# The order of blocks and tiles inside a group of the attention matmuls

## The edit

In the first 30 groups of a pass the two inner loops change places: the tile `t` of the group is now outside and the block `j` inside. The waits for the banks are made at the first tile. The last two groups of a pass stay as they are. The matmuls and their number are the same.

```diff
-                    for j in range(nb):
-                        if k and g == 0 and j < BANKS and j % 2 == 0:
-                            pe.wait_ge(bank_free, pairs_before(k - 1) + min(j // 2 + 1, len(pairs(k - 1))))
-                        for t in range(G):
+                    for t in range(G):
+                        for j in range(nb):
+                            if k and g == 0 and t == 0 and j < BANKS and j % 2 == 0:
+                                pe.wait_ge(bank_free, pairs_before(k - 1) + min(j // 2 + 1, len(pairs(k - 1))))
                             last = block_tile(k, g, t, j)
                     last.then_inc(slot_free, 1)
```

## The computation

```python
h_prime = (x @ weight.T).reshape(n, heads, f_out)
alpha_src = jnp.sum(h_prime * att_src, axis=-1)
alpha_dst = jnp.sum(h_prime * att_dst, axis=-1)
C = alpha_src[None, :, :] + alpha_dst[:, None, :]
adj_t = adj_matrix.T[..., None]
tau = adj_t * jnp.exp(jnp.maximum(0.2 * C, C))
tau_sum = jnp.sum(tau, axis=1, keepdims=True)
att_weights = tau / tau_sum
z = jnp.einsum('mnh,nhf->mhf', adj_t * att_weights, h_prime)
# ... z + bias, then layernorm(x + z)
```

## Baseline

| what | before |
|---|---|
| time, median of 3 runs | 1441.66 us |
| time of the profiled execution | 1441.86 us |
| its span in the profile | 1440.1 us |
| TensorE busy (matmul) | 1366.5 us, 95% |
| VectorE busy | 1365.4 us, 95% |
| ScalarE busy | 1367.4 us, 95% |
| mean granted TensorE clock | 0.988 |
| chain that ended last | PE 61%, ACT 34%, DVE 2% |

### Its profile

How to read it: one execution, slowest core, us unless ns; L and a number is a source line. 1 busy time by engine, 2 the same in 40 slices (tenths; PEclk the granted TensorE clock), 3 DMA queues, 4 the chain that set the end, 5 groups by cost and what they waited for, 6 DMA issues and landing times.

```text
span 1440.1 us, 59054 instructions
## 1 busy us (share of the span) xinstructions
PE 1366.5 (95%) x27532; PEld 1359.8 (94%) x27532; DVE 1365.4 (95%) x1700; ACT 1367.4 (95%) x1239; POOL 132.0 (9%) x136
## 2 busy tenths in 40 slices
PE   5777999999999999999999999999999999999996
PEld 5776989999999999999989999999999999999896
DVE  5999989989999999999999989999999999899996
ACT  3799999999999999999999999999999999899994
POOL 1100110100001100101000001000002000002000
PEclk9899999999999999999999999999999999999999
DMA  8993999538889358899267889277887175694200
GB/s 185 177 194 134 151 134 147 85 111 101 74 104 135 88 112 97 69 128 123 76 141 67 80 118 135 72 135 69 104 116 106 67 132 53 86 135 92 80 3 16
DMA packets 91069, 152.50 MB, mean 106 GB/s; under 512 B 3772, under 2 KB 78152, under 8 KB 90824
## 3 DMA queue, kind: packets, MB, share of 16 engines
q0 software_dynamic: 59136, 67.12, 52.7%
q1 hardware_dynamic: 31688, 81.61, 16.2%
HBM read 332.73 MB, written 17.31 MB: 243 GB/s over the span
## 4 chain that ended last, share of the span: by engine, by line
PE 61%; ACT 34%; DVE 2%; issue 2%; DMA 1%; SPq 0%; POOLq 0%; DVEq 0%; POOL 0%; ACTq 0%
PE psum L841 38%; ACT masks_raw L444 33%; PE psum L845 14%; PE psum L850 8%; ACT vals L430 1%; DVE masks_raw L514 1%; DVE masks_raw L639 0%; DMA drow<-first_dst_scores_dram 0%; PE psum L810 0%; DMA vals<-in_xT_dram 0%; DVE stage L661 0%; ACT stage L452 0%; DVE flat L597 0%; DVE bn L692 0%; DVE vals L609 0%
## 5 line engine op out<-in xcount | busy, mean ns | idle before, releaser
L841 PE MATMUL psum<-vals,masks_raw 128*128 128x132 f16 (+1 forms) x16384 | 1345.0, 214 | 49.2 <-DVE masks_raw L639 29.4
L444 ACT ACTIVATE masks_raw<-drow,s_steep 128x1280 fp8e4<-128x1280 f32 (+2 forms) x1139 | 1327.7, 1262 | 11.1 <-PE psum L850 8.8
L841 PEld LDWEIGHTS psum<-vals,masks_raw 128*128 128x128 fp8e4 x16384 | 1191.8, 97 | 52.3 <-issue 31.7
L845 PE MATMUL psum<-vals,adj 128*128 128x132 f16 x5376 | 957.4, 221 | 1.2 <-issue 1.2
L639 DVE TENSOR_TENSOR masks_raw<-masks_raw,adj 128x2560 uint16<-128x2560 uint16 (+2 forms) x448 | 612.7, 1368 | 13.7 <-issue 13.2
L514 DVE TENSOR_SCALAR masks_raw<-drow,s_neg 128x1280 fp8e4<-128x1280 f32 (+2 forms) x653 | 523.5, 828 | 18.1 <-PE psum L850 13.9
L845 PEld LDWEIGHTS psum<-vals,adj 128*128 128x128 fp8e4 x5376 | 516.8, 96 | 3.1 <-issue 3.1
L850 PE MATMUL psum<-vals,flat 128*128 128x66 f16 x3712 | 236.0, 192 | 0.4 <-issue 0.4
L850 PEld LDWEIGHTS psum<-vals,flat 128*128 128x128 fp8e4 x3712 | 226.5, 96 | 0.5 <-issue 0.5
L389 POOL DMA_DIRECT2D adj<-in_adj_dram x112 | 92.4, 828 | 1175.4 <-PE psum L850 910.9
L850 PE MATMUL psum<-vals,adj 128*128 128x66 f16 x1920 | 180.3, 192 | 1.0 <-issue 1.0
(11 more groups left out here) (60 smaller groups left out, 150.0 us busy)
## 6 DMA issues: line engine op xcount, KB each, us to landing
adj<-in_adj_dram POOLq DMA_DIRECT2D x80, 640.0 KB, 11.0
vals<-vals_dram SPq DMA_DIRECT2D x48, 792.0 KB, 5.0
drow<-dst_scores_dram SPq DMA_DIRECT2D x10, 1280.0 KB, 10.4
vals_dram<-vals SPq DMA_DIRECT2D x16, 792.0 KB, 6.1
adj<-in_adj_dram POOLq DMA_DIRECT2D x16, 512.0 KB, 8.2
adj<-in_adj_dram POOLq DMA_DIRECT2D x16, 384.0 KB, 24.4
vals<-in_xT_dram SPq DMA_DIRECT2D x8, 512.0 KB, 6.8
x_res<-in_x_dram SPq DMA_DIRECT2D x5, 640.0 KB, 10.2
```

What stands on the lines that cost most here:

```text
L444: last = nc.scalar.activation(masks[:, i % RING, h, t, 0:width(k)], d[:, h], ACT.Sigmoid, scale=STEEP, bias=s_steep[:, n, hh:hh + 1], satu ...
L841: nc.tensor.matmul(psum[:, bank, o:o + w], masks[:, i % RING, h, t, js], vals[:, n, h, 0:w], start=n == 0 and o == 0, stop=False, skip_gro ...
L845: return nc.tensor.matmul(o, adj8[:, n, js], vals[:, n, :, VA:VT], start=False, stop=n == NT - 1, skip_group_check=True)
```

## Timing with the edit

Change in run time: -0.4%.

| what | before | after |
|---|---|---|
| time, median of 6 runs | 1441.48 us (1440.75 to 1442.66) | 1435.57 us (1432.32 to 1439.39) |
| ratio of the times | | 0.996, 95% interval 0.9944 to 0.9975 |
| time of the profiled execution | 1441.86 us | 1439.39 us |
| its span | 1440.1 us | 1437.6 us |
| mean granted TensorE clock | 0.988 | 0.988 |

The change makes the kernel 5.9 us (0.4%) faster. The profiled execution of the changed kernel is the slowest of its six, so the two spans differ by 2.5 us only.

The account below looks back on a forecast made before the run. It took TensorE as the bound, ScalarE and VectorE close behind. No change in pace plus at most 1.2 us at pass starts, partly taken up by the ring of six slots, gave 1442.2 us, range 1438.8 to 1445.5 us.

Parts of the forecast that it names:

- the pace: Steps between tiles' matmuls: same block or next block both cost about 0.175 us, so no change expected.
- The start of a pass: TensorE's wait for the second pair of banks: 0.19 us in the pass examined, 1.2 us at most in all.
- What bounds it: Where the change acts: TensorE bounds, ScalarE and VectorE close behind, all three busy 95% of the span.
- The rival named: All 13 pass starts lose 1.05 us of lead, ending at about 1455 us; slower by over 0.2% had chance 0.15.
- the 6 starts that had waited: Pass starts where TensorE waited in the old kernel, 12.5 us together; 0.2 us more each, 1.2 us at most.

## Review

### Why the prediction was wrong

It said 1442.2 us, practically no change, in a range of 1438.8 to 1445.5 us, and gave "faster by over 0.2%" a chance of 0.12. Measured were 1435.57 us against 1441.48, 0.4% faster.

**What made the kernel faster.** The matmuls' moving side, the feature values of a source tile, changes less often. Block by block, TensorE went from the values of tile 0 to those of tile 1 and back for each block; tile by tile it does so once in a group. Three ordinary groups of twenty tile-blocks each took 10.50 us before and 10.43 us after. With the old order and the values of one tile for both tiles of a group they took 10.43 us, and the kernel 1433.54 us against 1440.08 of the kernel before, run beside it on the same chip (ratio 0.9955). With the new order and values that alternate from block to block they took 10.50 us, and the kernel 1440.32 us against 1440.26. Masks of one tile (1439.04 against 1440.08 us) and another PSUM bank for the second tile (1439.25 against 1440.08 us) changed nothing.

**The step that failed: the pace.** The prediction read two steps from the timeline of the old kernel, 521.42 to 521.59 us (same block, next tile) and 521.59 to 521.77 (next block), called both 0.175 us and said that the new order "only has more of the second step". It does not. The old order's step to the next block also goes back from tile 1 to tile 0; both of its steps change the values. The new order's usual step goes to the next block with the same values, and the old trace has no such row at all. Nor do both old steps cost the same: by the start times in nanoseconds the matmuls of tile 0 take 172.5 ns of an ordinary block and those of tile 1 take 177.0 ns (173 and 174 ns in the new order), which the rows show as 0.17 and 0.18 us and the prediction as 0.175 us for both. The whole effect was too small for such rows: about 2 ns in the 350 ns of a block's two tiles, read from rows with 10 ns resolution. On a busy TensorE of 1366.5 us, 0.5% is worth 7 us.

**The start of a pass: right in kind.** The prediction said that a pair of banks would be wanted every 0.35 us, too early for the second, with 0.19 us lost in the pass it looked at. The second pair was waited for, with 0.11 us lost: the matmul followed the end of VectorE's row by 0.06 us, where 0.15 us was taken from the first pair. All TensorE's waits for those copies rose from 12.5 to 14.6 us, where 1.2 us at most were forecast. That rise is of another kind: it lies in the waits before the first block of a pass. In this pass 1.37 us were waited for, where it had been 0.90, in the twelfth 1.5 where it had been 0.9, and at the start of the tenth, which had not waited, 0.9 us, since TensorE was done sooner with a pass that ScalarE bounds. With only the first group of a pass put back into the old order the kernel took 1434.03 us, a ratio of 0.9955 where the whole change has 0.996; what the start costs is not resolved.

**What bounds it: only half looked at.** The prediction named TensorE with ScalarE close behind, and did not ask which passes belong to which. A gain in pace counts only where TensorE is last. A pass of ten blocks has 22 groups (of its first 30) that save 0.023 us and 8 that save 0.014 us (2.433 to 2.419 by the start times; in these a second set of masks stands in the adjacency's place and the matmuls are 66 columns wide), together 0.62 us. Over all 128 blocks of the 14 passes that would be 12.8 x 0.62 = 7.9 us. But in the seventh pass, as in the fifth and the eleventh, the chain that ended last runs through ScalarE's comparisons (in the ninth it does so in the new kernel only). By the start times these four passes take 104.6 us each in both kernels. The chain of the kernel before in the seventh pass (start us, us, what):

```profile
627.44 86.90 ACT masks_raw L444 x70
714.35 0.71 issue
715.05 11.54 ACT masks_raw L444 x10
726.59 0.99 issue
727.59 2.62 ACT masks_raw L444 x2
...
731.45 0.27 PE psum L841 x2
```

The chain of the changed kernel:

```profile
626.62 86.85 ACT masks_raw L444 x70
713.47 0.77 issue
714.24 11.42 ACT masks_raw L444 x10
725.65 1.12 issue
726.77 2.60 ACT masks_raw L444 x2
...
730.61 0.27 PE psum L841 x2
```

The same chain of the same length: 104.0 us from the first row to TensorE's first matmul of the next pass in both. There TensorE is done sooner and waits longer for its banks. From the start of the sixth pass to that of the eighth the old kernel takes 210.03 us (521.42 to 731.45) and the new one 209.38 (521.23 to 730.61): 0.65 us, what one of the two passes saves. The four passes of this kind give back 4 x 0.62 = 2.5 us. The first and the thirteenth did not get shorter either (91.61 us in both kernels; 86.73 and 86.72), which is 0.4 and 0.5 us. That leaves 7.9 - 2.5 - 0.9 = 4.5 us, an estimate that lies within the 3.6 to 8.1 us that the interval of the ratio holds.

Pass by pass the estimate does not come out. By the start times of the two profiled executions the second, third, sixth, eighth, twelfth and fourteenth pass became 4.0 us shorter together, but the fourth and the tenth became 0.7 and 0.8 us longer. TensorE stood still for 1.5 us in the fourth, where it had been 0.1 us, and for 4.9 us in the tenth, where it had been 2.5 us. So a pace that TensorE gains can be lost in waits in these passes too. The longest wait in the fourth, 1.3 us at its seventh group, has no releaser in the profile, and why it arose is open. The execution of the new kernel is the slowest of its six, 2.5 us below that of the old one.

**The rival named**, all 13 starts losing 1.05 us, did not happen. But in every pass from the fourth to the twelfth, also where TensorE had not waited for its first block, the first group took 3.56 to 3.60 us instead of 3.50, by the start times. The prediction counted only the 6 starts that had waited, with 0.2 us each.

The Trainium skill, page "TensorE: Matmul & The Clock Gate", section "Back-to-back issue gap", gives N / 2.4 + 2.5 ns as the isolated gap from one matmul to the next on a warm engine; for 132 columns an estimate by it is 57.5 ns. The trace agrees in size, with 56.7 to 60.6 ns. For a stream of weight loads and matmuls, which this kernel is, the same section of the Trainium skill has about 81 ns at 128 columns; the trace differs, with at most 60.6 ns at 132, and the measurement decides. The spread from 56.7 to 60.6 ns is what this case is about, and by the formula the order would change nothing. The Trainium skill's page "SBUF — State Buffer", section "Specifications (TRN2)", says that a read pays a penalty each time it crosses into a new 16-byte line. The values of a source tile lie 792 bytes apart, which is no multiple of 16, so that neighbouring tiles start at different places in such a line. That this makes the difference was not tried, and no run here shows it.

### What to carry to other kernels

Before saying that a step of the new order "is there already" in the old trace, write down for each operand what changes in that step; here the moving side changed in both old steps, and in the new order it changes only once a group. Where TensorE is full and its matmuls are short, keep the moving operand's tile across the inner loop when PSUM has room for it; here that was worth 0.4% of the kernel. A gain in one engine's pace counts only in the stages that it bounds: split it by pass before multiplying.

### What was not expected of the hardware

- The start-to-start interval of matmuls with the same shape and dtype depends on what the moving side read before: 60.1 ns for the first matmul after a step from tile 0 to tile 1, 56.7 ns for the same matmul when the one before read tile 1 too. With the values alternating in the new order it is 60.0 ns again after such a step. At 2.4 GHz, the level granted there (1.00), the difference is about 8 cycles.
- The step back from tile 1 to tile 0 does not show it at the first matmul (56.7 ns). Even with one tile's values throughout, one interval of three is 60 ns, that from the second head's matmul to the adjacency's. Which addresses cost it is open.
- Taking the fp8 weights from two tiles in turn instead of from one, and adding to one PSUM bank in six matmuls in a row instead of three, cost nothing: 10.51 us for three groups in both runs, against 10.50 us.
